# Bases of one composed tile: two 2 MB transfers released by gathers, in place of eight 512 KB pieces in the edge stage

**Profiler page.** The page is one execution under the profiler, slowest core; times in us unless marked ns, Lnnn a source line. Parts: engine busy times, 40 slices in busy tenths (PEclk is TensorE's granted clock), DMA queues, the critical chain, the costliest instruction groups (busy, mean ns, idle before and its releaser), DMA issues.

```text
span 486.3 us, 6858 instructions
## 1 busy us (share of the span) xinstructions
PE 464.7 (96%) x2310; PEld 315.0 (65%) x2310; DVE 294.8 (61%) x576; ACT 205.1 (42%) x368; POOL 106.8 (22%) x116
## 2 busy tenths in 40 slices
PE   7989889999999998999999999999999799999995
PEld 2334346666666665966676686666766468788884
DVE  5886799899889898384021689866131106441323
ACT  1788885456446444372054214655231014332000
POOL 0000177778777620000000420000000051000000
PEclk9999999999999999999999999999999999999998
DMA  8969677988888845999698799668985742200011
GB/s 248 426 244 416 232 221 229 303 286 263 275 299 285 305 154 230 399 349 358 274 390 339 279 329 382 252 229 349 378 346 200 303 133 64 87 1 0 23 44 43
DMA packets 29639, 121.21 MB, mean 249 GB/s; under 512 B 4330, under 2 KB 7354, under 8 KB 25246
## 3 DMA queue, kind: packets, MB, share of 16 engines
q1 hardware_dynamic: 17950, 92.33, 50.1%
q0 software_dynamic: 7856, 24.91, 15.8%
q10 hardware_dynamic: 3792, 3.43, 2.3%
HBM read 113.85 MB, written 6.82 MB: 248 GB/s over the span
## 4 chain that ended last, share of the span: by engine, by line
PE 76%; DMA 12%; DVE 7%; issue 3%; DVEq 1%; ACT 0%; SPq 0%
PE ps L1447 16%; PE ps L1502 12%; DMA basis<-in_basis 11%; PE ps L1289 11%; PE ps L1325 9%; PE ps L1540 8%; PE ps L1373 4%; PE ps L1377 4%; PE ps L1374 3%; PE ps L1485 3%; PE ps L1314 2%; DVE x L1001 2%; PE ps L1255 1%; DVE X L936 1%; DVE rlo L1008 1%
## 5 line engine op out<-in xcount | busy, mean ns | idle before, releaser
L619 POOL DMA_DIRECT2D X<-w_layer x32 | 16.8, 657 | 211.5 <-DMA w_layer<-ev 211.5
L1289 PE MATMUL ps<-basis,sel 128*32 128x512 f32 x496 | 59.2, 610 | 4.1 <-DMA basis<-in_basis 4.0
L1325 PE MATMUL ps<-xT_lo,xT_hi 128*128 128x512 f32 x237 | 60.6, 401 | 1.2 <-DVE x L1001 1.2
L610 POOL DMA_INDIRECT X<-u_rows,esrc x40 | 45.3, 1132 | 71.5 <-DMA u_rows<-X 57.5
L1325 PEld LDWEIGHTS ps<-xT_lo,xT_hi 128*128 128x128 f32 x237 | 42.7, 188 | 16.8 <-issue 6.5
L1540 PE MATMUL ps<-Xr,CT_r 128*128 128x512 f32 x200 | 47.0, 389 | 0.0
L610 POOL DMA_INDIRECT x_sb<-u_rows,esrc x39 | 43.5, 1117 | 12.6 <-issue 10.4
L1540 PEld LDWEIGHTS ps<-Xr,CT_r 128*128 128x128 f32 x200 | 37.5, 188 | 7.8
L698 ACT ACTIVATE rhi<-x 128x512 fp32r<-128x512 f32 x60 | 35.1, 630 | 13.7 <-DVE x L1001 13.5
L1008 DVE SCALAR_TENSOR_TENSOR rlo<-x,rhi 128x512 fp32r<-128x512 f32 x60 | 39.4, 685 | 0.0
L1289 PEld LDWEIGHTS ps<-basis,sel 128*32 128x32 f32 x496 | 14.7, 111 | 35.9 <-issue 28.5
(11 more groups left out here) (232 smaller groups left out, 806.2 us busy)
## 6 DMA issues: line engine op xcount, KB each, us to landing
basis<-in_basis SPq DMA_DIRECT2D x29, 2048.0 KB, 10.5
X<-in_eaT SPq DMA_DIRECT2D x20, 256.0 KB, 4.4
basis<-in_basis SPq DMA_DIRECT2D x8, 512.0 KB, 7.1
X<-w_layer POOLq DMA_DIRECT2D x32, 128.0 KB, 3.0
w_layer<-ev SPq DMA_DIRECT2D x13, 256.0 KB, 10.5
X<-in_WhhT SPq DMA_DIRECT2D x3, 1024.0 KB, 15.0
basis_apart<-in_basis SPq DMA_DIRECT2D x1, 2048.0 KB, 19.2
X<-in_WihT SPq DMA_DIRECT2D x2, 1024.0 KB, 10.7
```

Of the source, the lines that this page charges most:

```text
L610: nc.gpsimd.indirect_dma_start(gat[e % GATHERS], None, t["u"][:, :], bass.IndirectOffsetOnAxis(ap=esrc[:, e:e + 1], axis=0)).then_inc(gat_ ...
L1289: mm = pe.matmul(bank[32 * g:32 * g + 32], sel[:, layer, s], held[:, g, s2], start=(s == 0), stop=(s == 3), tile_position=(0, 32 * g))
L1325: mm = pe.matmul(ps[:, EA_BANKS[s]], part[:, u % 2, s * P:(s + 1) * P], w, start=(i == 0), stop=(i == 2))
```

**Starting point.**

| | us |
|---|---|
| median of 3 runs | 487.66 |
| lowest and highest | 487.29, 491.65 |
| the profiled execution's own time | 488.14 |
| its span in the profile | 486.3 |
| TensorE (PE) busy, share of the span | 464.7, 96% |
| VectorE (DVE) busy | 294.8, 61% |
| ScalarE (ACT) busy | 205.1, 42% |
| GpSimd (POOL) busy | 106.8, 22% |

**Task.**

```python
# L0: 9375+ edges over 625 nodes (here 10000), HD = 512, ED = 128
m_in = concatenate([h[src], edge_attr], axis=1)
m = relu(m_in @ W1.T + b1) @ W2.T + b2
agg = segment_sum(m, dst, num_segments=625)
gi, gh = agg @ W_ih.T + b_ih, h @ W_hh.T + b_hh      # GRU gates r, z, n
# L1, twice: basis (30, 512, 512), att (2, 30)
w = einsum('rb,bio->rio', att, basis)
msg = where(edge_type == 0, sigmoid(x_j @ gate_w[0]) * x_j @ w[0],
                            sigmoid(x_j @ gate_w[1]) * x_j @ w[1])
out = segment_sum(msg, row, 625) + x @ root + bias
```

**Change tried.**

```diff
@@ constants
+GATHERED = (72, 77)
@@ SyncE's queue
-            sp.wait_ge(early_full, EARLY)
             for half in range(SLOTS):
-                rows_of_half = basis_rows(0, EARLY, half).rearrange("p (g n) -> p g n", g=4)
-                slot = basis[:, half].rearrange("p g s o -> p g (s o)")
                 for g in range(4):
                     load_attributes(plain + 4 * half + g)
                     if half == 0:
                         sp.dma_start(W2T[:, g], t["W2T"][:, g]).then_inc(w2_in, 16)
                     else:
+                        if g == 0:
+                            sp.wait_ge(early_full, EARLY)
                         sp.dma_start(bn_rows[:, g], t["bn"][g].broadcast_to([P, H])).then_inc(const_in, 16)
-                    sp.dma_start(slot[:, g], rows_of_half[:, g]).then_inc(basis_in[half], 16)
+            sp.wait_ge(early_full, EARLY)
+            for c in range(SLOTS * EARLY, SLOTS * (EARLY + 1)):
+                e = GATHERED[c % SLOTS]
+                sp.wait_ge(gat_in[e % GATHERS], 16 * (e // GATHERS + 1))
+                layer, tile, group = c // (2 * WT), c // 2 % WT, c % 2
+                sp.dma_start(basis[:, c % SLOTS].rearrange("p g s o -> p (g s o)"),
+                             basis_rows(layer, tile, group)).then_inc(basis_in[c % SLOTS], 16)
@@ TensorE, compose
-                        pe.wait_ge(basis_in[c % SLOTS], 16 * (c // SLOTS + 1 + 3 * (c >= SLOTS * EARLY) - missing))
+                        pe.wait_ge(basis_in[c % SLOTS], 16 * (c // SLOTS + 1 - missing))
```

**Predicted.** TensorE was taken to bound the kernel through the edge stage, with room on the DMA engines. Gain 0 there plus a likeliest 0.3 us compose wait gave 488.0 us, range 486.8 to 490.2.

**Outcome.** New time over old: 1.0077, so slower.

| | before | changed |
|---|---|---|
| median of 20 runs each, us | 487.81 | 491.62 |
| lowest and highest | 486.06, 493.46 | 488.80, 495.88 |
| the profiled execution's own time | 488.14 | 492.25 |
| its span | 486.3 | 490.5 |

The ratio is 1.0077, with a 95% interval of 1.0054 to 1.0100: the kernel became slower by 2.6 to 4.9 us. It is outside the range of the prediction (486.8 to 490.2).

The account below looks back on a forecast made before the run.

Parts of the forecast that it names:

- No gain from a stage with fewer transfers in it: Edge stage: additions reading gathered rows waited for TensorE, never a DMA, so removing the basis pieces gains about 0.
- The second slot wanted near 186.6 us: First composed tile behind the edges: starts at 184.66 us, reads the first slot for 16 matmuls, then wants the second.
- the second transfer 7.4 to 8.5 us long when it is alone: Second 2 MB basis transfer, gathers and attributes over: 7.4 to 8.5 us, landing at 184.5 to 186.5, just in time.
- The first transfer there by 179 us: End of the edge stage: the first 2 MB basis transfer, released by gather 72 near 169 us, lands by 179.
- Gather 77 lands 4.6 us after its issue, about 177 us: End of the edge stage: gather 77, issued at 172.24 us, takes the median 4.6 us, then releases the second transfer.
- the likeliest wait of 0.3 us: Compose behind the edges: TensorE waits 0 to 1 us for the second slot, most likely 0.3 us.
- The strongest way to the slower side: First 2 MB delays gathers 74 to 78; gather 77 lands near 180, second transfer at 190.5, 4 us late; about 492 us.
- The likeliest case: Whole kernel: 0 from the edge stage and 0.3 us of wait in the compose, giving 488.0 us.
- A slip at the compose passes on one to one: After the first composed tile: what follows starts from its end with the same transfers, so any slip carries through in full.

**Why the prediction was wrong.**

The main cause of the outcome: the first 2 MB transfer of bases, issued at 168.4 us, was in flight when gather 77 was issued. That gather's time to landing went from 4.2 us to 9.5 us. The second 2 MB transfer waits for that gather, so it was issued at 181.2 us instead of near 177. TensorE then stood 3.0 us before the second slot, in a stage where it is the bound, and what followed was that much later. Another 0.8 us went on TensorE between 177 and 181.3 us, most likely to gather 75, late for the same reason. The kernel became 3.8 us slower between the medians (491.62 against 487.81 us, ratio 1.0077). Two runs, on another chip beside the kernel before, show that it takes both parts. With the first slot put back into pieces and the second still one transfer behind gather 77, gathers landed in 3.4 to 4.7 us and the ratio to before was 1.0002. With the second slot put back and the first still one transfer, gathers took 8.8 to 10.2 us but released no transfer of bases; TensorE stood 0.33 us, and the ratio was 0.9999. Their intervals end at 1.0031 and 1.0028, below the 1.0054 at which that of the changed kernel begins.

Point by point:

- No gain from a stage with fewer transfers in it: right. The additions of the kernel before waited for TensorE, not for a gather. Gathers issued from 130 to 140 us landed in 4.2 us instead of 5.9 at the median, and the stage was no shorter. The cost of the stage was put at nothing, though, and the wait that is most likely for the late gather 75 lies in it.
- The second slot wanted near 186.6 us, and the second transfer 7.4 to 8.5 us long when it is alone: right. TensorE was ready at 186.7, and the transfer took 8.5 us. The sum of the two was slightly off: 177 and 7.4 to 8.5 give 184.4 to 185.5, not 184.5 to 186.5, so by its own terms no wait was left.
- The first transfer there by 179 us: it took 11.8 us among the gathers and landed at 180.2. TensorE wanted it only at 184.7, so this cost nothing directly.
- Gather 77 lands 4.6 us after its issue, about 177 us: this is the step that failed. The 4.6 us were the median of gathers beside single pieces of 512 KB with gaps of some 12 us between them, and the median hides that the gathers issued within 1.5 us of such a piece and the attributes in front of it took 6.0 to 8.2 us in the kernel before. The change itself puts 2 MB into the very stretch in which gather 77 is issued, and the median was kept. The gather took 9.5 us, so the likeliest wait of 0.3 us became 3.0.
- The strongest way to the slower side, the first transfer holding up gathers 74 to 78 and about 492 us: that was what happened, for the reason given, but the number is partly luck. Gather 77 landed at 181.1 where 180 was named, the transfer took 8.5 us where 10.4 was taken, and the wait was 3.0 us, not 4; the time came to 491.6 us with the 0.8 us before the compose and the slower later transfer. This way was treated as the tail and left out of the range. The likeliest case had no row that supported it: the trace of the kernel before has no gather beside a 2 MB transfer.
- A slip at the compose passes on one to one: right within what one execution shows. It was 3.4 us at the next composed tile; a later transfer of bases added 0.8 us in the profiled execution.

The Trainium skill, page "DMA: Bandwidth & Descriptors", section "Queues, rings and completion order", says that each DMA engine takes its queues in turn and drains a whole packet of one before it goes to the next. By that rule a gather waits behind basis packets at every turn, and behind larger ones for longer. The traces agree in direction: the last three gathers took 9.5 us at the median beside one 2 MB transfer, which shows as 128 packets of 8 KB or more, 7.1 us beside the same bytes in four pieces, whose packets are smaller, 11.8 us beside 4 MB, and 4.6 us in the kernel before. That taking turns is what holds the gathers up is argued and not shown; the runs show that they are held up and by how much.

What stays open is the size in some kernels. With both transfers released by gather 72 the medians differ by 4.7 us, while the chain of the profiled execution, the quickest of six, shows a slip of 1.9 us at the next composed tile; with the first transfer moved to 129 us it is 3.3 against 1.6 us. One trace of each can't tell whether the hold-up varies between executions or later transfers take their share. All four kernels in which neither slot comes in pieces spread over the stage were slower, by 2.8 to 4.7 us, and the two in which one slot does were not. Each of the four traces has a wait of 1.5 to 3.0 us on TensorE that explains most or part of this, but a further cost that they share is not excluded. Nor was the changed kernel run again on the chip of those two.

**What to carry to other kernels.**

When a change makes one transfer wait for another, price the gating transfer under the traffic that the change itself puts beside it, and not by its median in the old trace. A transfer that isn't on the path has slack only until something is hung on it: 5 us more to land cost 0.3 us of TensorE's time in one trace while mostly covered by eight buffers of gathers, and 3 us once a 2 MB load waited for one of them. The Trainium skill advises at least 1 MiB for each DMA for bandwidth (page "DMA: Bandwidth & Descriptors", section "Rules for kernel authors"). Here TensorE was the bound of the stage and not the DMA engines, and small pieces among latency-bound gathers were as fast (487.8 us) as either slot alone as one transfer (488.5 and 488.6 us, against 488.3 beside them) and faster than both together (491.6 us).

**What the runs showed of the hardware that was not expected.**

- A gather of 256 KB issued by GpSimd at the end of the stage takes 3.3 to 4.8 us to land with little beside it, 8.7 to 10.2 us with one 2 MB transfer of SyncE's queue in flight, and 11.2 to 12.7 us with two; the same 2 MB in four transfers of 512 KB made it 7.1 to 7.5 us.
- A 2 MB transfer shows as 128 packets of 8 KB or more, as many as it has rows of 16 KB. In the same 11 us the gathers' queue moved 1.13 MB beside it and 1.41 MB beside the same bytes in small packets.
- The hold-up doesn't need the end of the stage. The same transfer issued at 129 us raised the gathers around it to 10.3 us at the median, more than eight buffers cover: two additions waited 2.5 us in all for gathers.
- The 2 MB transfer suffers as well: the first took 11.8 us to land among gathers, and 11.3 us at 129 us; the second, with the gathers nearly over, took 7.7 to 9.7 us in four kernels.
